# A projection moved ahead of a gather in a scan kernel, and three changes to its preparation

## The diff under test

1. In state 6, PE takes x_proj of the next chunk before the gather of state 4, not after it.
2. Five warm-up products at the start, not three.
3. In the first chunk's preparation, the table of exp and log is loaded after x_proj's result has been copied out, not after the last silu.
4. GpSimd builds the whole taps of block 2 (unsplit float32 diagonals) only when VectorE has made both sets of split diagonals.

```diff
@@ tensor, emit
                 for s in range(ST):
                     if S and (n.off or s >= 1):
                         spread_c(n, s, par)
+                    if A and s == 6:
+                        x_proj(n)
                     if O and s < 2:
                         gather_up(n.shift(-1), ST - 2 + s, (n, s))
...
                     if S and s == 5:
                         z_in(n, 0)
-                    if A and s == 6:
-                        x_proj(n)
                     if X and s == 7:
                         x_in(n, 0)
...
             pe.wait_ge(zeroed, 1)
-            warm_up(3, hst[:, 0, 0])
+            warm_up(5, hst[:, 0, 0])
             steps(pe, emit)
@@ scalar, silu_of_first
                 nc.scalar.activation(u[:, m, :], pre[:, m, :], ACT.Silu).then_inc(u_first, 1)
-                if m == FIRST_ORDER[-1]:
-                    act.wait_ge(u_first, ND)
-                    nc.scalar.preload_act_table_set("natural_log_exp_and_others")
@@ scalar, take
                 if A and s == 7:
                     x_low(n, 1 - par)
+                    if early:
+                        nc.scalar.preload_act_table_set("natural_log_exp_and_others")
@@ gpsimd
+            pool.wait_ge(diag_set, 2)
             whole_taps(2)
             pool.wait_ge(whole_set, 1)
             whole_taps(1)
```

## The computation

```python
xin, z = split(einsum('bhwc,oc->bhwo', x_hwc, in_proj_w), 2)   # 384 channels each
xact   = silu(depthwise_conv3x3(xin) + conv_b)                 # u
xp     = einsum('bld,od->blo', x_flat, x_proj_w)               # "x_proj": dt_low (12), B (16), C (16)
delta  = softplus(dt_low @ dt_proj_w.T + dt_proj_b)
# scan over 2304 positions, for 384 channels x 16 states
h = exp(delta * A) * h + delta * u * B;   y = sum_s(h * C) + u * D
out = layernorm(y) * silu(z);  fused = fuse(out_proj(out)) + fuse_b
x = x + instance_norm(fused)
# second layer: windows, sedenion weights, gelu, projection, MLP (the change touches nothing of it)
```

## Baseline

| | before |
|---|---|
| time, median of 3 | 727.02 us (725.78 to 727.38) |
| profiled execution, its own time | 727.2 us |
| its span, slowest core (all cores 721.3 to 725.4) | 725.4 us |
| VectorE busy | 522.7 us (72%) |
| TensorE busy, products | 636.0 us (88%) |
| GpSimd busy | 411.9 us (57%) |
| ScalarE busy | 388.6 us (54%) |
| mean granted TensorE clock, by core | 0.934 to 0.943 |

### Its profile

One profiled execution on the slowest core, in us unless ns is written; L12 is line 12 of the kernel. 1 busy time (PEld: TensorE's weight loads), 2 busy tenths in 40 slices (PEclk: granted clock), 3 DMA queues, 4 the chain that ended last, 5 costly groups with the idle time before them and its releaser, 6 DMA issues. The chain is left out here.

```text
span 725.4 us, 10579 instructions; the slowest of 8 cores (721.3 to 725.4 us)
## 1 busy us (share of the span) xinstructions
PE 636.0 (88%) x3759; PEld 511.9 (71%) x3759; DVE 522.7 (72%) x834; ACT 388.6 (54%) x759; POOL 411.9 (57%) x281
## 2 busy tenths in 40 slices
PE   8998698779788978896677679699999999999998
PEld 4674475557556745664455556498999999999997
DVE  6798999899989989998999995684334243333334
ACT  2766667776777669667766654453403133123143
POOL 3199899789988997998899873662000000000000
PEclk9999899899899989998965779989999999999999
DMA  8256656366555646465667610400000000000000
GB/s 178 52 122 113 103 102 116 70 88 95 110 84 83 107 89 100 78 109 96 144 146 139 118 25 1 99 1 1 1 13 13 1 13 2 13 13 1 14 3 23
DMA packets 38692, 48.65 MB, mean 67 GB/s; under 512 B 7152, under 2 KB 37872, under 8 KB 38384
## 3 DMA queue, kind: packets, MB, share of 16 engines
q1 hardware_dynamic: 35520, 44.36, 33.5%
q10 hardware_dynamic: 3120, 3.62, 1.6%
HBM read 45.90 MB, written 2.06 MB: 66 GB/s over the span
## 5 line engine op out<-in xcount | busy, mean ns | idle before, releaser
L909 POOL TENSOR_TENSOR drive<-du,brow 128x1152 f32<-128x1152 f32 x95 | 250.9, 2643 | 9.4 <-DMA brow<-rows_dram 9.4
L1010 DVE TENSOR_TENSOR_SCAN hst<-far,carry,drive 128x384 f32<-128x384 f32 x160 | 154.9, 1001 | 2.3 <-ACT far L717 2.2
L717 ACT ACTIVATE far<-delta,aneg 128x384 f32<-128x384 f32 x192 | 110.8, 583 | 61.0 <-DVE hst L1010 56.8
L500 PE MATMUL gather<-ident,prod 128*128 128x128 f32 x864 | 125.5, 297 | 19.5 <-ACT gather L717 19.3
L500 PEld LDWEIGHTS gather<-ident,prod 128*128 128x128 f32 x864 | 112.4, 154 | 29.3 <-issue 22.0
L1407 PE MATMUL wps<-xm,weights 128*128 128x144 f32 x768 | 128.7, 291 | 0.8 <-POOL tpm L1335 0.8
L1311 POOL TENSOR_SCALAR trs<-tmv 96x3 f32<-96x3 f32 x16 | 4.5, 284 | 206.0 <-DVE tmv L1621 205.4
L884 POOL TENSOR_TENSOR prod<-hst,crow 128x384 f32<-128x384 f32 x96 | 97.5, 1016 | 39.9 <-DVE hst L1010 22.0
L1407 PEld LDWEIGHTS wps<-xm,weights 128*128 128x128 f32 x768 | 107.8, 192 | 3.3 <-issue 1.4
L495 PE MATMUL cps<-low,pick_r 128*128 128x384 f32 x96 | 52.7, 549 | 48.8 <-DVE prod L1000 48.8
L1000 DVE TENSOR_TENSOR prod<-hst,cps 128x768 f32<-128x768 f32 x96 | 89.1, 928 | 4.5 <-issue 2.9
(11 more groups left out here) (224 smaller groups left out, 1164.9 us busy)
## 6 DMA issues: line engine op xcount, KB each, us to landing
brow<-rows_dram SPq DMA_DIRECT2D x96, 192.0 KB, 4.2
crow<-crows_dram SPq DMA_DIRECT2D x96, 192.0 KB, 4.2
out_dram<-x_a SPq DMA_DIRECT2D x8, 144.0 KB, 1.7
weights<-wmm_dram ACTq DMA_DIRECT2D x1, 1024.0 KB, 7.7
weights<-wkt_dram ACTq DMA_DIRECT2D x1, 1024.0 KB, 7.9
x_a<-x_dram SPq DMA_DIRECT2D x1, 936.0 KB, 8.5
out_dram<-x_b SPq DMA_DIRECT2D x8, 72.0 KB, 2.0
weights<-wmt_dram ACTq DMA_DIRECT2D x1, 512.0 KB, 6.7
```

The lines of the kernel that those rows point to most:

```text
L500: return nc.tensor.matmul(gather_flat[:, bass.ts(b, P)], src[:, b % ND, bass.ts(b // ND, P)], ident[:], is_transpose=True, start=(s == 0 a ...
L717: nc.scalar.activation(decay[m], delta[:, par, m, :], ACT.Exp, scale=aneg[:, m, s:s + 1]).then_inc(decayed.sem, 1)
L909: nc.gpsimd.tensor_tensor(drive[:, t % RING], du[:], brow[:, t % RING, :].unsqueeze(1).broadcast_to([P, ND, TC]), ALU.mult).then_inc(drive ...
L1010: nc.vector.tensor_tensor_scan(hst[:, s % RING, m, :], decay[m], drive[:, s % RING, m, :], carry[:, s, m:m + 1] if n.off else 0.0, ALU.mul ...
```

## A guess before measuring

VectorE was taken to set the pace while the six chunks are scanned. Waits of 9.6 us less 0.3 for overruns, plus 0.9 at the start: 727.0 - 9.3 - 0.9 = 716.8 us, range 714.0 to 720.5.

## On the chip

The edit saved 1.1% of the run time.

| | before | after |
|---|---|---|
| time, median | 727.02 us | 719.15 us (four runs: 718.35, 718.90, 719.41, 739.53) |
| ratio after to before | | 0.9892, 95% interval 0.9870 to 0.9915 |
| span, slowest core | 725.4 us | 717.1 us |
| VectorE busy | 522.7 us | 523.3 us |
| TensorE busy, products | 636.0 us | 626.6 us |

A forecast was written before the change was run, and what follows sets the result against it.

The forecast's parts named there:

- The waits of VectorE's scans in state 8: Scans waiting for gathers queued behind x_proj on PE, in five chunks: 9.6 of 11.0 us to be gained.
- x_proj overruns the idle time by 0.3 us: In state 6, x_proj's six products, 3.8 us at the low clock, overrun PE's idle time: 0.3 us off the gain.
- The start: Before the first scan: waiting with whole taps leaves about 1.4 us, the table load gives back some 0.5: net 0.9 us.
- the diagonals: At the start on VectorE: 3.17 us beside GpSimd's whole taps, 1.35 us without them, 1.8 us off that path.
- the table load's new place: At the start, the 1.28 us load leaves x_proj's eviction and lands ahead of the softplus: some 0.5 us given back.
- The warm-up products: At the start, five should have PE's clock up, so its input projections leave about 1.4 us of the 1.8.
- Nothing behind the scans changes: After the scans of the chunks, the rest of the run was to take the same time: no gain or loss.
- The forecast's way to slower: u late, x_proj delays the gather; state 7's scan stands 2.21 and some 0.5 us, five chunks: 728.6 us; chance 0.02.

## Review

### Why the prediction was right in time and direction, and where two terms were off

The main cause of the measured 7.9 us is that x_proj no longer stands, at TensorE's low clock, in PE's queue between two gathers. Before, PE idled 3.46 us in state 6 of chunks 1 to 4 (2.65 us in chunk 0). Then it ran a gather and x_proj, in a middle chunk in 2.15 + 3.8 us at a granted clock of 0.53 (3.8 us is the stretch from 130.90 to 134.73 us in the trace; the later chunks had 3.6 to 3.7 us). The next gather came late, and the scan of state 8 stood for about 2 us. With x_proj in the idle time both run at 1.00, in 2.15 + 1.17 us, and the scan no longer waits.

With x_proj left in its old place, behind the gather, and four products of no use put into the idle time, the kernel took 718.61 us, as fast as the change (719.15 us, from 727.02): holding the clock up is enough, and the order by itself is not needed. Whether the order alone would be enough at the low clock was not run. An estimate from the trace says yes: from 124.43 us on, x_proj at 3.84 us and the gather at 2.15 us would end at 130.42 us, and PE's next work began at 130.48 us. By this estimate the wait needed both, the place in the queue and the low clock, and the change takes away both. It also fills the idle time with work that is due anyway.

The Trainium skill, "TensorE: Matmul & The Clock Gate", section "HAM oscillation — how this bites in real kernels", tells of a clock that drops when the engine idles between bursts; the traces agree, 0.53 after the idle time of 3.46 us and 1.00 where it was filled.

- *The waits of VectorE's scans in state 8, forecast as 9.6 us over five chunks.* They all went: the sum of scans' waits for gathers fell from 11.0 to 1.1 us. But only 8.1 us of them moved the end, in chunks 1 to 4 (from the update of du in chunk 0 to that in chunk 4 the trace had 271.66 us before and 263.52 us after, each on its slowest core; core by core this stretch shrank by 5.0 to 8.4 us). This is the term that was mis-sized: all five chunks were taken as paced by VectorE. Chunk 0 is paced by GpSimd, which works there from its first drive to the update of delta without a gap, and stands 1.3 us for that update; so a wait of VectorE costs nothing. What was won in state 8 came back four states later, when VectorE's update of delta stood behind GpSimd's products and took 4.44 us, before 2.37 us. With x_proj put back behind the gather in chunk 0 alone, the wait of 1.54 us was back and the kernel took 719.20 us, the same. The timeline of GpSimd before the change had shown it, with no idle time from 35.61 to 83.50 us. The page's digits do not: GpSimd stands at 0.8 to 0.9 or more in chunk 0, but also in most slices of the later chunks, where the waits counted.
- *x_proj overruns the idle time by 0.3 us, at the low clock's 0.63 us a product record.* It did not happen. Moved into the idle time, x_proj also ended the cause of its own slow pace: 2.15 us for six records, 0.36 us each.
- *The start (warm-up products, table load, order of the taps), forecast as 0.9 us.* Alone the three changes there made 726.29 us against 726.51 us, a ratio of 0.9994 (0.9984 to 1.0005): at most 1.2 us, likely near 0.2. The step that failed was to size it from one core of one trace. Over the eight cores of that trace the first scan came at 34.24 to 37.31 us (mean 35.7), and 36.62 us was a late one. Two more traces with the old start have means of 34.8 and 34.7 us, three with the new start 34.7, 34.6 and 34.9 us. So the new start is hardly faster on the mean; its spread over the cores was 33.84 to 35.24 us against 34.07 to 37.31 us. Two of its parts were seen rightly: the diagonals went from 3.17 to 1.36 us, and the table load's new place costs 0.2 to 0.5 us (from the start of the first x_proj to the first scan 13.0 us, with the old place 12.5 us in two runs and 12.8 us in the one before). The warm-up products had little to raise: from 8 to 12 us PE's granted clock was already 1.00 on seven of the eight cores before, and 0.57 on the slowest.
- *Nothing behind the scans changes.* Nearly so. From the update of du in chunk 4 to the end of the span the old order took 365.2 us, with the old start and with the new one, and the new order 365.9, 365.9 and 366.1 us in three kernels: 0.6 us or more were lost there. Within it, two output products, behind chunks 4 and 5, ran at another clock than before, for the better once (granted 0.58 to 0.84, PE 3.61 to 2.48 us, VectorE's wait 1.81 to 0.70 us) and for the worse once (0.72 to 0.54, 2.88 to 3.82 us, 1.08 to 2.03 us): 1.1 us won, 0.95 us lost. Where the rest went is open.
- *The sum.* Forecast were 10.2 us, measured 7.9 us. Chunk 0 cost 1.5 us of that, the start some 0.7 us and the stretch behind chunk 4 some 0.6 us, and the overrun gave 0.3 us back. That makes 7.7 us; the interval (0.9870 to 0.9915) is 3.3 us wide. 719.15 us lies in the range of 714.0 to 720.5 us.
- *The forecast's way to slower: u comes late, and x_proj holds the gather up.* It did not come: in the changed kernel u was ready at 122.60 + 1.17 = 123.8 us, x_proj had ended at 126.6 us, and the gather's own decay let it start only at 127.97 us.

### What to carry to other kernels

When PE idles in front of a dense piece on the critical path, look in the trace at what clock that piece ran, and ask which due work could stand in the gap: here x_proj fell from 3.8 to 2.15 us and the gather from 2.15 to 1.17 us. Before a wait is counted once for each chunk, look in each chunk at who is idle. Where another engine had no gap, in chunk 0, the wait cost nothing, and its removal showed up as a longer instruction four states later. And size what hangs on the first loads from several cores and traces, or leave it near zero.

### What was not expected of the hardware

VectorE's update of delta, 1.36 us where GpSimd idles, took 4.44 us in chunk 0, and it stood not only for the GpSimd instruction that was running when it came but for the next one too: it began at 79.50 us, in GpSimd's product of 79.12 to 80.15 us, and ended at 83.94 us, 1.22 us after the drive of 80.10 to 82.72 us. Two GpSimd instructions back to back left VectorE no room between them. It was so on all eight cores: the update began inside the product and took 4.02 to 4.44 us.

The low clock came here without one long gap. After the change PE was busy for 1.17 us between 126.6 and 130.5 us, with idle times of 1.39 and 1.34 us, and the gather that followed took 2.12 us, not 1.14 (granted clock 0.50 from 130.4 to 133.2 us):

```profile
130.48 0.69 PE L495 MATMUL cps<-low,pick_r 128*128 128x384 f32 x1 [1.34 <-DVE prod L1000]
```

Seven of the eight cores show the same. On the eighth the idle times were the same (1.39 and 1.34 us) and the gather took 1.14 us: so the idle times alone do not say which clock comes, and what does is open. The slow gather cost nothing, as the scan that needed it came later still.
